# Mixture-of-experts layer on eight cores: every token through all eight experts, or sorted (token, expert) pairs through their own expert only

**Trace summary.** One profiled execution on the slowest core, in us unless ns is written; L12 is line 12 of the kernel. 1 busy time (PEld: TensorE's weight loads), 2 busy tenths in 40 slices (PEclk: granted clock), 3 DMA queues, 4 the chain that ended last, 5 costly groups with the idle time before them and its releaser, 6 DMA issues.

```text
span 1605.3 us, 23743 instructions; the slowest of 8 cores (1595.9 to 1605.3 us)
## 1 busy us (share of the span) xinstructions
PE 1482.4 (92%) x6944; PEld 670.2 (42%) x6998; DVE 844.8 (53%) x2133; ACT 529.4 (33%) x1013; POOL 124.9 (8%) x229
## 2 busy tenths in 40 slices
PE   3559998999999999999999999999999999999973
PEld 1324443244444444444444444444444444444432
DVE  5746666145654466446653665356634664466543
ACT  4633335304540354024411442044403440244100
POOL 3000000000000000000000000000000000000011
PEclk9769998699999999999999999999999999999995
DMA  9201111021222122222222222212221222222158
GB/s 212 80 1 27 28 27 27 8 39 34 40 40 40 27 40 40 43 32 34 38 47 33 41 34 44 36 33 40 40 40 27 40 40 41 32 35 39 21 119 215
DMA packets 36267, 74.53 MB, mean 46 GB/s; under 512 B 4832, under 2 KB 4832, under 8 KB 36144
## 3 DMA queue, kind: packets, MB, share of 16 engines
q0 software_dynamic: 31392, 55.71, 22.1%
q1 hardware_dynamic: 4752, 17.30, 3.1%
HBM read 120.10 MB, written 8.39 MB: 80 GB/s over the span
## 4 chain that ended last, share of the span: by engine, by line
PE 87%; DVE 4%; DMA 4%; issue 3%; ACT 1%; DVEq 0%; another core or an unknown queue 0%; SPq 0%; ACTq 0%
PE pb L367 56%; PE pb L456 25%; DMA y<-otm 2%; DMA xln<-xm 1%; PE pb L415 1%; PE pb L413 1%; DVE acc L621 1%; PE pb L383 1%; PE pb L394 1%; PE pb L298 1%; DVE stat L481 1%; DVE otm L629 1%; PE pb L304 0%; PE pb L430 0%; ACT etu L736 0%
## 5 line engine op out<-in xcount | busy, mean ns | idle before, releaser
L367 PE MATMUL pb<-xn_fm,wgu 128*128 128x512 bf16 x4096 | 914.9, 382 | 2.2 <-ACT wbc L693 0.9
L367 PEld LDWEIGHTS pb<-xn_fm,wgu 128*128 128x128 bf16 x4096 | 396.2, 99 | 472.0 <-issue 20.4
L456 PE MATMUL pb<-act_w,wdb_ 128*128 128x512 bf16 x2000 | 445.5, 382 | 5.8 <-DVE acc L621 2.2
L621 DVE TENSOR_TENSOR acc<-acc,pb 128x512 bf16<-128x512 bf16 x256 | 175.9, 687 | 281.6 <-PE pb L456 281.5
L456 PEld LDWEIGHTS pb<-act_w,wdb_ 128*128 128x128 bf16 x2048 | 200.9, 98 | 249.2 <-issue 12.6
L736 ACT CAST etu<-pb 128x512 bf16<-128x512 f32 x224 | 131.3, 586 | 244.3 <-PE pb L367 244.3
L575 DVE TENSOR_SCALAR etu<-etu,sbu 128x512 bf16<-128x512 bf16 x256 | 91.7, 358 | 215.7 <-ACT etu L736 215.5
L734 ACT CAST etg<-pb 128x512 bf16<-128x512 f32 x224 | 131.4, 587 | 162.1 <-PE pb L367 162.1
L697 ACT ACTIVATE et<-etg 128x512 bf16<-128x512 bf16 x256 | 161.8, 632 | 23.5 <-DVE etg L570 23.5
L725 ACT CAST wbc<-pb 128x512 bf16<-128x512 f32 x28 | 15.7, 587 | 392.9 <-PE pb L430 392.8
L589 DVE TENSOR_TENSOR act_w<-etu,et2w 128x512 bf16<-128x512 bf16 x256 | 109.1, 426 | 43.5 <-DVE et2w L585 40.1
(11 more groups left out here) (103 smaller groups left out, 465.3 us busy)
## 6 DMA issues: line engine op xcount, KB each, us to landing
wgu<-Wg POOLq DMA_DIRECT2D x64, 256.0 KB, 4.0
wgu<-Wu POOLq DMA_DIRECT2D x64, 256.0 KB, 4.8
wdb_<-Wd POOLq DMA_DIRECT2D x64, 256.0 KB, 3.9
xln<-xm SPq DMA_DIRECT2D x16, 512.0 KB, 6.3
y<-otm SPq DMA_DIRECT2D x16, 512.0 KB, 5.8
xres<-xm POOLq DMA_DIRECT2D x16, 256.0 KB, 7.4
xln<-xw SPq DMA_DIRECT2D x1, 512.0 KB, 4.9
sWiT<-WiT POOLq DMA_DIRECT2D x1, 256.0 KB, 10.2
```

What stands on the lines that cost most here:

```text
L367: ins = t.matmul(bank[:, 0:STW], wgu[:, 2 * par + up, dc, :], xn_rhs(st, dc), start=(dc == 0), stop=(dc == NDC - 1))
L456: ins = t.matmul(bk[:, 0:STW], wdb_[:, k % 2, ic, :], act_w[:, ic, st * STW:(st + 1) * STW], start=(ic == 0), stop=(ic == NDC - 1), skip_g ...
L621: v.tensor_add(acc[:, fc, sl], acc[:, fc, sl], pb[4 + idx % 2][:, 0:STW]).then_inc(s_acc, 1)
```

**Timings so far.**

| what | value |
|---|---|
| time, median of 3 | 1605.65 us |
| span of the profiled execution, slowest core | 1605.3 us (cores 1595.9 to 1605.3) |
| TensorE (PE) busy | 1482.4 us, 92% |
| VectorE (DVE) busy | 844.8 us, 53% |
| ScalarE (ACT) busy | 529.4 us, 33% |
| GpSimd (POOL) busy | 124.9 us, 8% |
| chain of work that ended last | PE 87%, DVE 4%, DMA 4%, issue 3% |
| bytes moved by the core's DMA engines | 74.53 MB, mean 46 GB/s |

**Task.**

```python
xn = layernorm(x)                                   # 16384 tokens x 1024
# a recurrence over the sequence, state of 128
u, sp = xn @ Wi.T + bi, xn @ Ws.T + bs
state = tanh(state @ A.T + u_t @ B.T) + sp_t        # for each token t
attn  = (state @ C.T) @ Wo.T + bo
# mixture of experts: E = 8 experts, the top K = 2 of each token
logits = xn @ router_weight
top_vals, top_idx = top_k(logits, 2)
w = zeros(T, 8); w[t, top_idx] = softmax(top_vals)
gate, up = (xn @ gate_up_proj[e] + bias)[..., ::2], [..., 1::2]   # 1024 each
gate, up = minimum(gate, 7), clip(up, -7, 7)
act  = (up + 1) * gate * sigmoid(1.702 * gate)
ffn  = sum over e of w[:, e] * (act @ down_proj[e] + down_bias[e])
out  = x + attn + ffn
```

**Change tried.** The kernel is rewritten around the experts. The normalised tokens are also stored as rows in a scratch array in memory. The 4,096 (token, expert) pairs get positions in 39 blocks of 128, each block of one expert: ranks come from matmuls with a triangle of ones, a token list per block from 32 one-hot matmuls, and a table of the weight pieces to be loaded ahead of each pair of blocks from comparisons on VectorE. In the main loop two blocks at a time go through gate, up and down; GpSimd gathers a block's token rows by indirect DMA, TensorE transposes them and holds the tokens as its stationary operand, and 512 columns of weights move past. Each of six weight chunks has two places, and TensorE picks the one that holds its expert by an address in a register. The chunks are loaded by indirect DMAs with indices from the table (128 rows each of 18,432 bytes float32, or 16,384 bytes for down); an index out of bounds loads nothing. Always 39 blocks are computed. A block's result, scaled by its routing weight, is stored to a second scratch array; after the last block each tile of 128 tokens gathers its two rows, and TensorE adds them to the recurrence's output, VectorE adds x. The recurrence's steps sit between the groups of eight matmuls; `u @ B` is folded into one matrix, and `C @ Wo` into another. Layer statistics use bn_stats. The core of the diff (NB = 39, NPS = 20 pairs of blocks, NXG = 6, NOUT = 3, NPAIR = 32, NCK = 6, SLOT = 4608):

```diff
+    d_W = [nc.dram_tensor("W%d" % k, [NEXP * 128, SLOT if k < 4 else 4096], F32, kind="ExternalInput").ap()
+           for k in range(NCK)]
+    d_xn = nc.dram_tensor("xn_rows", [NTOK, DM], BF16, kind="Internal").ap()
+    d_rows = nc.dram_tensor("pair_rows", [NB * 128, DM], BF16, kind="Internal").ap()
...
+        def piece(address):
+            a = bass.RuntimeValue.of_register_unchecked(
+                address, min_val=o_w[0], max_val=w_top, guaranteed_mod_val=0, out_of_modulus=64)
+            return wall[:, bass.ds((a - o_w[0]) // 2, 512)]
+        def chunk(k, sl):
+            first = (2 * k + sl) * SLOT
+            return wall[:, first:first + (SLOT if k < 4 else 4096)]
...
+        rt = at("rt", [128, 8, 2, DM], BF16, o_w[0])
+        xr = at("xr", [128, 8, DM], F32, o_w[2])
+        yo = at("yo", [128, 8, DM], F32, o_w[4])
...
-            def load_gu(k):
-                e, fc = divmod(k, NFC)
-                par = k % 2
-                if k >= 2:
-                    g.wait_ge(s_mup, NST * (k - 1))
-                g.dma_start(wgu[:, 2 * par], d_Wg[e, fc]).then_inc(s_wgu[par], 16)
-                g.dma_start(wgu[:, 2 * par + 1], d_Wu[e, fc]).then_inc(s_wgu[par], 16)
-            def load_d(k):
-                e, fc = divmod(k, NFC)
-                par = k % 2
-                if k >= 2:
-                    g.wait_ge(s_mdn, NST * (k - 1))
-                g.dma_start(wdb_[:, par], d_Wd[e, fc]).then_inc(s_wd[par], 16)
...
+            for k in range(4):
+                g.wait_ge(s_x[9 + 2 * k], 16)
+                g.dma_start(chunk(k, 0), d_W[k][0:128, :]).then_inc(s_spec[k], 16)
...
+            def rows_by(dst, src, idx, sm, top):
+                g.indirect_dma_start(out=dst, out_offset=None, in_=src,
+                                     in_offset=bass.IndirectOffsetOnAxis(ap=idx, axis=0),
+                                     bounds_check=top, oob_is_err=False).then_inc(sm, 16)
+            def gather(b):
+                rows_by(xg[:, b % NXG, :], d_xn, tokI[:, b:b + 1], s_xg[b % NXG], top_tok)
+            def gap_load(k, j):
+                for sl in range(2):
+                    n = 2 * k + sl
+                    idx = lt0I[:, n:n + 1] if j == 0 else ltI[:, n * NPS + j:n * NPS + j + 1]
+                    rows_by(chunk(k, sl), d_W[k], idx, s_w[k], top_w)
+            g.wait_ge(s_lt0, 1)
+            g.wait_ge(s_xn, NTC)
+            for k in range(2):
+                g.wait_ge(s_spec[k], 16)
+                gap_load(k, 0)
+            for k in range(4):
+                g.wait_ge(s_xs[k], 64)
+            g.wait_ge(s_tok, 1)
+            gather(0)
+            gather(1)
+            for k in (2, 3):
+                g.wait_ge(s_spec[k], 16)
+                gap_load(k, 0)
+            g.wait_ge(s_D, 5)
+            gather(2)
+            gather(3)
+            gap_load(4, 0)
+            gap_load(5, 0)
+            g.memset(wfm[:], 0.0).then_inc(s_wz, 1)
+            g.wait_ge(s_lt, 1)
+            for j in range(NPS):
+                if j + 1 < NPS:
+                    g.wait_ge(s_gr, count_read(j, 0))
+                    gap_load(0, j + 1)
+                for b in blocks_in(j + 2):
+                    if b >= NXG:
+                        g.wait_ge(s_xTp, b - NXG + 1)
+                    gather(b)
+                if j + 1 < NPS:
+                    g.wait_ge(s_ur, count_read(j, 0))
+                    gap_load(1, j + 1)
+                    g.wait_ge(s_gr, count_read(j, 1))
+                    gap_load(2, j + 1)
+                    g.wait_ge(s_ur, count_read(j, 1))
+                    gap_load(3, j + 1)
+                if 1 <= j:
+                    for h in range(2):
+                        g.wait_ge(s_mdn, count_read(j - 1, h))
+                        gap_load(4 + h, j)
+            for k in range(NOUT):
+                g.wait_ge(s_st[k], 16 * len(range(k, NB, NOUT)))
+            for t in range(NMC):
+                if t >= 8:
+                    g.wait_ge(s_mcb, t - 7)
+                for ch in range(2):
+                    rows_by(rt[:, t % 8, ch, :], d_rows, posi[:, ch * NMC + t:ch * NMC + t + 1],
+                            s_rt[t % 8], top_row)
...
+                s.dma_start(d_xn[(tc - 1) * 128:tc * 128, :], xnb[:, tc % 4, :]).then_inc(s_xs[tc % 4], 16)
+            for b in range(NB):
+                s.wait_ge(s_o, nth(b, 1))
+                s.dma_start(d_rows[b * 128:(b + 1) * 128, :], out[:, b % NOUT, :]).then_inc(s_st[b % NOUT], 16)
+            s.wait_ge(s_ur, 2 * NB)
+            def x_again(t):
+                if t >= 8:
+                    s.wait_ge(s_add, 2 * (t - 7))
+                s.dma_start(xr[:, t % 8, :], d_xm[t * 128:(t + 1) * 128, :]).then_inc(s_xr[t % 8], 16)
+            for t in range(8):
+                x_again(t)
+            for t in range(NMC):
+                s.wait_ge(s_add, 2 * (t + 1))
+                s.dma_start(d_y[t * 128:(t + 1) * 128, :], yo[:, t % 8, :]).then_inc(s_y[t % 8], 16)
+                if t + 8 < NMC:
+                    x_again(t + 8)
+            for k in range(8):
+                s.wait_ge(s_y[k], 32)
...
+                t.wait_ge(s_oh, c + 1)
+                ins = t.matmul(ptr[:, 0:3 * NB], oh[:, c, :], rhs[:, c, :], start=(c == 0), stop=(c == NPAIR - 1))
+            ins.then_inc(s_tk, 1)
...
+            def weights(b, start, k):
+                t.reg_add(address[k % 4], slot_of[b % 4], start + k * 1024)
+                return piece(address[k % 4])
+            def gate_up(j, h, up):
+                k = 2 * h + up
+                t.wait_ge(s_w[k], 32 * (j + 1))
+                if j == 0:
+                    t.wait_ge(s_spec[k], 16)
+                for b in blocks_in(j):
+                    bank = pb[2 * up + b % 2]
+                    if k == 0:
+                        t.wait_ge(s_xTv, b + 1)
+                    if h == 1:
+                        t.wait_ge(s_ur if up else s_gr, nth(b, 0))
+                    elif b >= 2:
+                        t.wait_ge(s_ur if up else s_gr, nth(b - 2, 1))
+                    for dc in range(NDC):
+                        ins = t.matmul(bank[:], xT[:, b % 4, dc, :], weights(b, o_w[k], dc),
+                                       start=(dc == 0), stop=(dc == NDC - 1))
+                    ins.then_inc(s_mu if up else s_mg, 1)
+                    step()
+            def down(j, h):
+                t.wait_ge(s_w[4 + h], 32 * (j + 1))
+                for b in blocks_in(j):
+                    if h == 0:
+                        t.wait_ge(s_aTv, b + 1)
+                        if b >= 2:
+                            t.wait_ge(s_o, nth(b - 2, 1))
+                    else:
+                        t.wait_ge(s_o, nth(b, 0))
+                    for fc in range(NDC):
+                        ins = t.matmul(pb[4 + b % 2][:], aT[:, b % 2, fc, :], weights(b, o_w[4 + h], fc),
+                                       start=(fc == 0), stop=(fc == NDC - 1))
+                    ins.then_inc(s_mdn, 1)
+                    step()
+            steps = [0]
+            x_transposes(0)
+            x_transposes(1)
...
+            for j in range(NPS + 1):
+                for b in blocks_in(j):
+                    t.reg_load(slot_of[b % 4], tb[0:1, b:b + 1])
+                before = blocks_in(j - 1)
+                after = blocks_in(j + 1)
+                if j < NPS:
+                    gate_up(j, 0, 0)
+                if before:
+                    act_transposes(before[0])
+                if j < NPS:
+                    gate_up(j, 0, 1)
+                if before[1:]:
+                    act_transposes(before[1])
+                if j < NPS:
+                    gate_up(j, 1, 0)
+                if after:
+                    x_transposes(after[0])
+                if j < NPS:
+                    gate_up(j, 1, 1)
+                if after[1:]:
+                    x_transposes(after[1])
+                if before:
+                    down(j - 1, 0)
+                    down(j - 1, 1)
+                if j in (13, 14):
...
-            def gu_part(e, fc, st, up, dcs):
-                k = e * NFC + fc
-                tile = k * NST + st
-                par = k % 2
-                bank = pb[2 * up + tile % 2]
-                if dcs[0] == 0:
-                    t.wait_ge(s_wgu[par], 32 * (k // 2 + 1))
-                    if tile == 0:
-                        t.wait_ge(s_wbc, NST)
-                        t.wait_ge(s_D, NU)
-                    if tile >= 2:
-                        if tile - 2 < NT_GU:
-                            t.wait_ge(s_vcu if up else s_vcg, tile - 1)
-                        else:
-                            t.wait_ge(s_cu if up else s_cg, tile - 1 - NT_GU)
-                for dc in dcs:
-                    ins = t.matmul(bank[:, 0:STW], wgu[:, 2 * par + up, dc, :], xn_rhs(st, dc),
-                                   start=(dc == 0), stop=(dc == NDC - 1))
-                if dcs[-1] == NDC - 1:
...
```

(207 more changed lines are left out.)

1096 lines of the change are left out of this document (514 added, 582 removed).

**Outcome.** The edit saved 50.8% of the run time.

| | before | after |
|---|---|---|
| time, median | 1605.85 us (4 runs) | 790.39 us (4 runs, 786.01 to 791.76) |
| ratio | | 0.4917, 95% interval 0.4903 to 0.4932 |
| span of the profiled execution, slowest core | 1605.3 us | 790.1 us (cores 757.6 to 790.1; its own time 791.76 us) |
| matmuls of 512 columns against expert weights | 6,144 | 1,872 |

A forecast was written before the change was run, and what follows sets the result against it. TensorE was taken to bound the loop. 120 us ahead, 473 us of loop, 35 us of weight waits, 12 us of drain and 86 us behind sum to 726, stated as 720 us, range 655 to 815.

The forecast's parts named there:

- The main cause: Main stage, bound by TensorE: 512-column expert matmuls fall from 6,144 (1,345 us) to 1,872 (410 us).
- The bare loop: Loop over 39 blocks, TensorE the limit: matmuls 410 us, transposes 48 us, recurrence steps about 15 us, together 473 us.
- 12 us of drain: Behind the loop, before the final gathers and output: the pipeline drains for 12 us.
- load and normalisation: Ahead of the loop: loading and normalising takes about 80 us, as in the kernel before.
- The sort: Ahead of the loop: a serial sort of some 100 VectorE operations and one gather, 40 us.
- Waits for weights: In the loop: weight chunks come in bunches, so 35 us of waits are added.
- the estimate of full engines: Weight loads in the loop: full DMA engines move about 160 GB/s, from 37 GB/s at 23% share before.
- The forecast's 340 us for the weights: DMA time in the loop for 50 MB of bf16 weights at about 160 GB/s: 340 us.
- The strongest way to slower: Indirect DMAs do not overlap: some 280 pieces at 4.0 us, 1,120 us, kernel about 1,810 us; slower overall given 0.025.
- Behind the loop: After the drain: gathered rows 8.4 MB, x 4.2 MB, output 8.4 MB at 244 GB/s, 86 us.
- The waits for the old kernel's last stores: End of the kernel before: 16 stores, 4 to 8 us each, took 55 us.
- 15 us for the steps: Recurrence steps on TensorE inside the loop: about 15 us added, by estimate.

**Why the prediction was right in sum and where it was off.**

The forecast was 720 us in a range of 655 to 815, with a gain by number of matmuls; measured were 790.4 us, 49% of the time before.

**The main cause held.** Before, all 2,048 tokens of a core went through eight experts, 6,144 matmuls of 512 columns; after, 39 blocks take 1,872. With six of eight experts left out of the old kernel it took 581.1 us instead of 1605.3, so a dense expert costs 170.7 us and all eight 1,366 us, with 240 us around them. In the new kernel the loop over blocks lasts 557 us on the slowest core (158.7 to 716 us) and 233 us lie around it. The outside is nearly the same: of the gain of 815 us the loop has 809, 1,366 against 557 us. The cause is the count of matmuls, whose length hardly changed (382 before, 390 ns after, as the profile models them). By the count alone the loop would take 1,872/6,144 of 1,366, which is 416 us; the 141 us above it are mainly the transposes and the waits below.

**The bare loop was sized right.** It was put at 473 us plus 12 us of drain (the last blocks' down projection, behind the last gate and up): 410 of matmuls, 48 of transposes, 15 of recurrence. With no weights loaded in the loop and the indirect DMAs for them not issued either, first to last matmul of gate and up is 456 to 459 us on every core, and to the last down projection it is 471 us on core 0 and 473 us on core 7, 12 us under the 485. TensorE was the limit, as forecast: VectorE is busy for 214 of 400 us there and TensorE for 389.

**Ahead of the loop, the term that was mis-sized: load and normalisation, put at 80 us as in the old kernel, took 114.** The sort, put at 40 us, took 45 (113.7 us to the first expert matmul at 158.7 us). Part of the miss was in the reading of the old trace: its last router logits are not at 80 us but at 94:

```profile
94.39 0.34 PE L324 MATMUL pb<-sWr,xn_fm 128*128 128x8 bf16 x8
```

The larger part is a wait that the forecast did not have. The old kernel keeps the normalised tokens on chip; the new one stores each tile to memory from four buffers, on the queue on which 17 loads of x had just been issued, and four weight chunks of 1,152 KB were issued on another queue while it waited. The first store landed after 46.7 us, and ScalarE stood 39.6 us. With those stores on ScalarE's queue the first expert matmul came 23 us earlier and the kernel took 767.7 and 774.0 us; with the four chunks issued after normalisation the sort began at 88.6 us, the first expert matmul came 25 us earlier and the kernel took 769.0 and 770.2 us. The forecast had priced the stores' bytes, but in the main loop, and not the place where a wait for them begins.

**Waits for weights were forecast at 35 us and the loop lost 80 on the slowest core (539.6 against 459.2 us between its first and last matmul of gate and up).** Two parts make it up, and only one was forecast. Late bytes: with nothing loaded in the loop but everything still issued, the loop fell by 52 us on core 0 and by 42 us on core 7; the estimate of full engines, some 160 GB/s, fits (share 0.92 at 165 GB/s from 159 to 300 us), and the chunks do come in bunches, but three of the waits on core 7 (3.85, 4.99 and 5.27 us) also dropped the granted clock to 0.50, where eight matmuls take 3.57 us for 1.89. (The forecast's 340 us for the weights do not follow from its 50 MB, which give 313 us at 160 GB/s; the chunks with their biases hold 54 MB, which do.) Empty DMAs: 228 indirect DMAs are issued whatever is loaded, two for each chunk and pair of blocks; by the bytes moved (115.94 against 68.25 MB) 42 of them load a chunk and 186 nothing. With nothing loaded and all 228 issued, cores 4 to 7 needed 480 to 498 us for the loop; with the 228 taken out, on another chip, 456 to 459, while cores 0 to 3 stayed at 456 to 458; the kernel went from 750.2 to 716.2 us. The strongest way to slower in the forecast was about indirect DMAs, but about their bytes in a row, and these did overlap with the matmuls; their issue alone was given no price.

**Behind the loop the forecast was 86 us, measured 74** (716 to 790 us), by two misses that partly cancel, which is luck: the engines moved 344 GB/s at a share of 0.97, where 244 GB/s had been taken from the old kernel's end, and they moved 25 MB instead of 21, as all 8.4 MB of x are loaded again there and not half of it. (The waits for the old kernel's last stores were read as 4 to 8 us each; its trace has 2.6 to 7.8. The sum does not use them.) The old kernel's loads of x there convert to bf16 on the way, the new one's do not; whether that makes the rate was not tested.

Sum: 39 us too little ahead, 37 too little in the loop with its drain (557 against 520), 12 too much behind; 726 becomes 790. What stays open is how empty indirect DMAs would hold up VectorE and ScalarE on cores 4 to 7 and not on 0 to 3. The trace shows no releaser for those waits. They are gone in the kernel without the DMAs, which speaks for the DMAs as the cause, but that kernel ran on another chip, and the mechanism is not shown.

**What to carry to other kernels.**

Count the matmuls first: a dense expert costs 171 us, and the new kernel with its sort, gather and scatter spends no more time outside its loop (233 us) than the dense one did (240 us). Then look for what the new scheme makes wait: a small store that frees a buffer does not belong on a queue behind the bulk loads, and weights that never come late were worth 42 us on the slowest core; spreading them evenly over the loop was not tried. An indirect DMA that skips all its rows is not free: it takes 1.0 us of GpSimd and 144 packets, and the loop with 228 of them was up to 39 us longer on half of the cores.

**What the runs showed of the hardware.**

- An indirect DMA whose 128 indices are all out of bounds still makes 144 packets (32,832 for 228) and takes 1.0 us of GpSimd. With them the loop was 24 to 39 us longer on cores 4 to 7 and no longer on cores 0 to 3; the two kernels ran on different chips.
- The page's "HBM read" counts the rows that were asked for, not those moved: 594.00 MB with all weights loaded, 594.00 MB with none loaded but all issued, 76.00 MB with the DMAs taken out. The line of DMA packets has the bytes moved: 115.94, 68.25 and 68.10 MB.
- A step of the recurrence between two groups of eight matmuls costs TensorE almost nothing where ScalarE's part of it is ready: groups of eight with a step before each began at 167.90 and 169.66 us, 1.76 us apart, and eight matmuls at 0.219 us alone are 1.75 us. The forecast had 15 us for the steps. On the slowest core of the new kernel TensorE also waited 16.9 us for ScalarE at the steps; with no indirect DMAs for weights in the loop these waits were gone.
- Reading the weights at an address held in a register did not lengthen the matmul: 379 ns as the profile models it in the old form and in the new one (medians).
